# Fetching five gathered tiles row by row from ScalarE's DMA queue in a graph-network kernel

### What does this kernel compute?

```python
h = silu(edge_scalars @ fc_w1 / sqrt(8));  weight = h @ fc_w2 / sqrt(64)       # (E, 192)
sc_s, sc_v = _fctp(xs, xv, node_attr, sc_w0, sc_w1)                            # each node's own part
f_s, f_v = _fctp(xs, xv, node_attr, lin1_w0, lin1_w1)
gs, gv = f_s[edge_src], f_v[edge_src]                                          # gather
edge_feat = concat([gs*ys*w1_, sum(gv*yv)*w4_, gs*yv*w2_, gv*ys*w3_])          # (E, 384)
mid = segment_sum(edge_feat, edge_dst, num_segments=N)                         # scatter-add
conv = concat(_fctp(mid_s, mid_v, node_attr, lin2_w0, lin2_w1))
angle = 0.1 * (mid_s @ lin3_w) / sqrt(96) * node_attr
x = layernorm(x + cos(angle) * concat(sc_s, sc_v) + sin(angle) * conv)
```

### Which lines change?

ScalarE's queue fetches five more tiles (84, 148, 212, 276, 340) row by row. GpSimd no longer gathers them. Their row numbers are loaded to SBUF once; ScalarE loads them into registers 16 at a time, once in four pairs, and issues four row transfers a pair in pairs 2 to 161: two before the copy of `comb_sb` and two before the copy of `f_sb`. VectorE and GpSimd count the waits accordingly.

```diff
+ROWS_A_PAIR = 4
+ACT_PAIRS = P // ROWS_A_PAIR
+ACT_FIRST = 2
+ACT_FETCHED = tuple(2 * (ACT_FIRST + ACT_PAIRS * i + 40) for i in range(5))
...
     def gathered_up_to(pair):
 
-        return 16 * sum(n < edge_tiles and n not in FETCHED
+        return 16 * sum(n < edge_tiles and n not in FETCHED + ACT_FETCHED
...
     def wait_gathered(eng, pair):
...
+        for i, n in enumerate(ACT_FETCHED):
+            if n // 2 == pair:
+                eng.wait_ge(act_fetched[i % 2], (i // 2 + 1) * P * 16)
...
-                if j == 0 or n - 1 in FETCHED:
+                if j == 0 or n - 1 in FETCHED + ACT_FETCHED:
...
-            own = [n for n in range(edge_tiles) if n not in FETCHED]
+            own = [n for n in range(edge_tiles) if n not in FETCHED + ACT_FETCHED]
...
+            act.dma_start(act_rows_sb[:, :, :], act_rows).then_inc(act_rows_in, 16)
+            row_regs = []
+
+            def fetch_rows(k, half):
+
+                i, at = divmod(k - ACT_FIRST, ACT_PAIRS)
+                if k < ACT_FIRST or i >= len(ACT_FETCHED):
+                    return
+                n = ACT_FETCHED[i]
+                g, j = n // 2, n % 2
+                first = at * ROWS_A_PAIR + half * (ROWS_A_PAIR // 2)
+                if first == 0:
+                    if i == 0:
+                        act.wait_ge(act_rows_in, 16)
+                    if g >= X_RING:
+                        act.wait_ge(xt_ready, g - X_RING + 1)
+                        act.wait_ge(q_done, g - X_RING + 1)
+                if first % LOAD_REGS == 0:
+                    q = first // LOAD_REGS
+                    row_regs[:] = nc.values_load_multi_w_load_instructions(
+                        act_rows_sb[q:q + 1, i, :], engines=[mybir.EngineType.Activation],
+                        min_val=0, max_val=NODES - 1, skip_runtime_bounds_check_because="an edge's source is a node of the graph")[1]
+                for p in range(first, first + ROWS_A_PAIR // 2):
+                    act.dma_start(x_sb[p:p + 1, x_slot(g), j * ROWA:(j + 1) * ROWA],
+                                  (xa, x_odd)[j][bass.ds(row_regs[p % LOAD_REGS], 1), :]).then_inc(act_fetched[i % 2], 16)
...
             for k in range(-1, NPAIR + 4):
                 e, d, c, a = k - 4, k - 2, k - 1, k + 1
+                fetch_rows(k, 0)
                 if 0 <= e < NPAIR:
                     copy_combined(2 * e)
...
                     nc.scalar.copy(pt_sb[:, c % 2, :], PT[:, :]).then_inc(pt_copied, 1)
+                fetch_rows(k, 1)
                 if 0 <= k < NPAIR:
                     act.wait_ge(f_ready, k + 1)
```

More of the change, by code:

```diff
@@ L52, in wait, with gnn_program @@
         eng.wait_ge(sem, count)
-def gnn_program(nc, edge_tiles, xa, x_odd, x_last, src, src_rows, dst, dst_rows, ea4, ea8t, constants, acc, out):
+def gnn_program(nc, edge_tiles, xa, x_odd, x_last, src, src_rows, act_rows, dst, dst_rows, ea4, ea8t, constants, acc, out):
     fp32, i32, u16 = mybir.dt.float32, mybir.dt.int32, mybir.dt.uint16
@@ L133, in gnn_program @@
         src_sb = sb("src_sb", [P, NT], i32)
+        act_rows_sb = sb("act_rows_sb", [P // LOAD_REGS, len(ACT_FETCHED), LOAD_REGS], i32)
         row_sb = sb("row_sb", [P, NT], i32)
@@ L209, in gnn_program @@
         fetched = [sem(f"fetched{s}") for s in range(2)]
+        act_fetched = [sem(f"act_fetched{s}") for s in range(2)]
+        act_rows_in = sem("act_rows_in")
         src_in = sem("src_in")
@@ L1053, in layouts @@
         "src_rows": np.ascontiguousarray(src_p.T[list(FETCHED)]),
+        "act_rows": np.ascontiguousarray(src_p.T[list(ACT_FETCHED)].reshape(len(ACT_FETCHED), P // LOAD_REGS, LOAD_REGS).transpose(1, 0, 2)),
         "dst": dst_p,
```

### What did one profiled run look like?

One profiled execution on the slowest core, in us unless ns is written; L12 is line 12 of the kernel. 1 busy time (PEld: TensorE's weight loads), 2 busy tenths in 40 slices (PEclk: granted clock), 3 DMA queues, 4 the chain that ended last, 5 costly groups with the idle time before them and its releaser, 6 DMA issues. The chain is left out here.

```text
span 1556.4 us, 30545 instructions
## 1 busy us (share of the span) xinstructions
PE 1261.2 (81%) x8524; PEld 1112.3 (71%) x8524; DVE 932.2 (60%) x4681; ACT 816.8 (52%) x1877; POOL 1282.4 (82%) x1048
## 2 busy tenths in 40 slices
PE   6999999999999677677768777677776718889884
PEld 5888888888888676666667666666666617777774
DVE  4777777777777444444444443543434508999998
ACT  3666666666666343333334333333433404889886
POOL 7777888878888888888888878887878769999997
PEclk9999999999999888888888887888878969999997
DMA  9993444444444444444444444445444557999984
GB/s 369 387 374 92 72 67 69 67 66 69 68 69 65 62 67 60 58 60 67 61 61 61 69 77 76 59 68 82 76 67 75 86 129 305 384 402 406 407 336 178
DMA packets 116998, 220.68 MB, mean 142 GB/s; under 512 B 17856, under 2 KB 78128, under 8 KB 113504
## 3 DMA queue, kind: packets, MB, share of 16 engines
q0 software_dynamic: 74880, 64.18, 30.5%
q1 hardware_dynamic: 30544, 137.16, 22.7%
q10 hardware_dynamic: 11408, 17.39, 3.9%
HBM read 121.34 MB, written 97.32 MB: 140 GB/s over the span
## 5 line engine op out<-in xcount | busy, mean ns | idle before, releaser
L368 POOL DMA_INDIRECT acc<-shared,row_sb x391 | 621.5, 1589 | 135.5 <-issue 107.7
L759 DVE TENSOR_TENSOR shared<-FPT,shared 128x192 f32<-128x192 f32 x196 | 70.1, 358 | 489.2 <-ACT shared L623 486.4
L522 PE MATMUL XTZ<-constants_sb,x_shared 128*128 128x128 f32 x588 | 120.5, 319 | 200.5 <-DMA x_shared<-x_odd,src_sb 200.1
L355 POOL DMA_INDIRECT x_shared<-xa,src_sb x194 | 197.5, 1018 | 59.7 <-issue 37.2
L355 POOL DMA_INDIRECT x_shared<-x_odd,src_sb x193 | 195.8, 1014 | 58.8 <-issue 37.8
L522 PEld LDWEIGHTS XTZ<-constants_sb,x_shared 128*128 128x128 f32 x588 | 67.9, 154 | 229.3 <-DMA x_shared<-x_odd,src_sb 213.7
L631 ACT COPY shared<-XTZ 128x384 f32<-128x384 f32 x196 | 93.9, 479 | 257.8 <-PE XTZ L522 257.4
L481 PE MATMUL OC<-constants_sb,shared 128*128 128x193 f32 x784 | 224.9, 372 | 0.0
L464 PE MATMUL OC<-shared 128*128 128x161 f32 x784 | 195.6, 334 | 2.8 <-ACT shared L595 2.1
L595 ACT ACTIVATE shared<-OC,is_last 128x161 f32<-128x161 f32 x392 | 155.3, 396 | 65.1 <-PE OC L468 31.1
L468 PE MATMUL OC<-shared 128*128 128x161 f32 x782 | 185.8, 322 | 0.0
(11 more groups left out here) (92 smaller groups left out, 2680.7 us busy)
## 6 DMA issues: line engine op xcount, KB each, us to landing
acc<-xnt_zeros SPq DMA_DIRECT2D x50, 644.0 KB, 6.5
out<-shared SPq DMA_DIRECT2D x97, 320.0 KB, 9.7
shared<-acc SPq DMA_DIRECT2D x13, 2254.0 KB, 15.5
x_shared<-xa SPq DMA_DIRECT2D x12, 2254.0 KB, 10.7
dstrow_sb<-dst_rows ACTq DMA_DIRECT2D x49, 288.0 KB
acc<-shared,row_sb POOLq DMA_INDIRECT x391, 3.5
x_shared<-x_last SPq DMA_DIRECT2D x13, 448.0 KB, 10.6
x_shared<-xa SPq DMA_DIRECT2D x14, 322.0 KB, 3.1
```

The lines of the kernel that those rows point to most:

```text
L355: pool.indirect_dma_start(out=x_sb[:, slot, j * ROWA:(j + 1) * ROWA], out_offset=None, in_=(xa, x_odd)[j], in_offset=bass.IndirectOffsetOn ...
L368: pool.indirect_dma_start(out=acc, out_offset=bass.IndirectOffsetOnAxis(ap=row_sb[:, t:t + 1], axis=0), in_=comb_sb[:, k % RING, j, :], in ...
L522: last = nc.tensor.transpose(XT[:, b * P:(b + 1) * P], x_sb[:, x_slot(a), column:column + P], ident_sb[:, :])
```

### How long did it take before?

| | |
|---|---|
| time, median of 3 (lowest, highest) | 1559.44 us (1556.35, 1560.77) |
| the profiled execution: its time, its span | 1558.31 us, 1556.4 us |
| mean granted TensorE clock | 0.909 of full speed |
| busy: PE, DVE, ACT, POOL | 1261.2, 932.2, 816.8, 1282.4 us |
| the four tiles fetched by SyncE, first issues | 146.7, 315.2, 488.6 and 749.9 us |
| first load of `acc` for the second stage | 1273.8 us |

### Faster or slower?

The edit saved 0.57% of the run time.

| | before | changed |
|---|---|---|
| first measurement: median (lowest, highest) | 1560.11 us (1556.35, 1561.35) | 1552.24 us (1549.69, 1553.59) |
| ratio, 95% interval | | 0.9943 [0.9927, 0.9958] |
| a second one, on another chip | 1559.76 us (1555.35, 1563.38) | 1554.66 us (1550.48, 1558.00) |
| ratio, 95% interval | | 0.9963 [0.9947, 0.9979] |
| profiled execution: its time, its span | 1558.31, 1556.4 us | 1553.59, 1551.3 us |

A forecast was written before the change was run, and what follows sets the result against it. GpSimd's queue was taken to bound the edge stage; five gathers fewer at 1.32 us save 6.6 us, with no cost from ScalarE's rows: 1559.4 - 6.6 = 1552.8 us, predicted as 1553 us, range 1549 to 1562 us.

The forecast's parts named there:

- a busy share of 81%: GpSimd in the edge stage: steady near 81% whether TensorE is full or waits, so GpSimd sets the stage's time.
- a gap of 0.3 us after each transfer: GpSimd's queue in the edge stage: the same 0.3 us gap after each transfer fills the time it isn't busy.
- five gathers at 1.016 us plus 0.306 us of gap: GpSimd's queue: five gathers removed at 5 x 1.32 = 6.6 us, all of it reaching the kernel's end.
- at most 2.4 us for four rows: ScalarE's queue, pairs 2 to 161: added row transfers cost at most 2.4 us for four, from SyncE's 0.60 us a row.
- with nothing hidden: ScalarE's pace if no row issue overlaps a copy: 5.4 us a pair, against 4.8 us before, 3.0 us of them busy.
- this lead: GpSimd starts its scatters about 15 pairs behind ScalarE's copies, so the copies stay ahead.
- the strongest way to the other side: Register loads and issues slow ScalarE and TensorE to 6.7 us a pair; scatters wait; about 1,590 us; slower: 0.15.

### Why was the prediction right?

**The main cause.** The kernel became faster because GpSimd's queue, which sets the end of the edge stage, has five gathers fewer to issue. With the five tiles neither gathered nor fetched the kernel gained 6.6 us (4.5 to 8.4); the change itself gained 8.9 us (6.6 to 11.4) on one chip and 5.8 us (3.3 to 8.3) on another. With the row transfers added to ScalarE's queue and the five gathers kept, nothing was gained (1562.86 against 1559.86 us, ratio 1.001, interval 0.9993 to 1.0028). So the gathers taken out are the gain. The Trainium skill (Perfetto Trace Analysis, DMA Optimizations) says that balancing DMAs over the engines that can issue them may help when descriptor generation binds, with the engine looking busy. These runs agree (GpSimd was 81% busy), and show that what an issue costs the engine it leaves is the gain.

**What bounds the stage.** The prediction read GpSimd as the bound from a busy share of 81% that stayed the same whether TensorE was full or starved, the rest being a gap of 0.3 us after each transfer. That held: in every run that gained, its share was between 79.7 and 82.0% in each 100 us from 200 to 1200 us, while TensorE's between 200 and 300 us went from 100 to 93% (the change) or to 86% (each row transferred twice).

**The size.** The forecast was five gathers at 1.016 us plus 0.306 us of gap, 6.6 us. The run without them measured just that, but with an interval of 4.5 to 8.4 us the exact match is luck; its profiled execution and that of the changed kernel end the edge stage 4.5 and 4.4 us earlier than before. Twenty gathers left out gained 23.1 us (20.6 to 25.7), 1.16 us each and not 1.32: the gathers that stay took 6 ns more each, and the scatters' sum rose by 1.3 us, for reasons that no run shows. The first measurement's 8.9 us is no second effect that the runs confirm; a group of gathers had a mean of 1003 to 1025 ns in these profiles, and 10 ns over 380 of them are 4 us.

**The cost on ScalarE.** The prediction set at most 2.4 us for four rows, and 5.4 us a pair "with nothing hidden". Measured: 5.26 us, from 4.82. The nearness is luck, for 5.4 us was no upper bound. It adds 3.0 us of copies and 2.4 us of rows, and leaves out the time in which ScalarE waits for TensorE between its copies, about 1.8 us a pair (4.8 - 3.0). With that time the same terms give 7.2 us a pair, more than the 6.98 us at which the kernel took 1659 us (each row transferred three times). The waits did not go away: ScalarE waited 1.6 us a pair for TensorE before, and still did in the changed kernel between 200 and 600 us. What kept the pace low is that the rows were cheaper than feared, two in 0.63 us and a register load of 1.3 us in four pairs, some 1.6 us a pair and not 2.4, and that they lay largely under a copy and the wait for TensorE behind it. What isn't hidden comes largely from the load of 16 registers, once in four pairs, which starts the first row 1.3 us later: the next copy then stood idle 1.89 us, not 0.66, and (1.89 - 0.66) / 4 = 0.31 us is most of the 0.44 us a pair (an estimate from one such load).

**Why that cost nothing.** GpSimd needs 5.74 us for two scatters with their 1.41 gathers, and its scatters start far behind the copies, since 120 gathers go first. The prediction put this lead at about 15 pairs; in the changed kernel it was 22 (44 copies of `comb_sb` had begun when the first scatter started at 157.04 us), so the reserve was larger than it said. With each row transferred twice a pair took 5.97 us up to pair 161, and the edge stage of the profiled execution still ended within 0.6 us of where it did with each row once (1269.94 and 1269.39 us). Three transfers a row made it 6.98 us a pair. There GpSimd had caught up with the copies by 545 us, its late scatters started 0.7 to 0.8 us after the end of the copy that they needed, and the kernel took 1659 us (one execution). So the strongest way to the other side, scatters that wait for copies at about 6.7 us a pair, is real. Where between 5.97 and 6.98 us it begins was not measured; the change, at 5.26 us, stays 0.7 us a pair below a pace that cost nothing clear of noise.

**What stays open.** The rows on ScalarE may cost 1 or 2 us. With the gathers kept the ratio gives 1.6 us more (-1.1 to 4.4; the medians differ by 3.0 us), and with each row twice the median lies 1.7 us above the changed kernel's. None of the runs settles it.

### What carries over to other kernels?

Look for the engine whose rate (operations in 100 us) stays the same while the others change from full to starved, and price the change by that engine's operation with its gap. Work may move to an engine even if this slows the pipeline there, as long as it takes no longer for its step than the bound engine does, plus what the head start allows over the stretch. Work that out ahead, with the waits of the receiving engine in the sum, for past it the loss is far larger than the gain (4 rows a pair -6 to -9 us, 8 rows -3 us, 12 rows +99 us in one execution). A higher clock or a busier TensorE says nothing by itself: the clock's mean rose from 0.909 to 0.93 in the run that added the rows, kept the gathers and gained nothing.

### What did the runs show of the hardware?

- GpSimd is not the only way to a gather: a transfer of one row by a register took ScalarE's queue 0.235 us, and the next row's began 0.40 us after it (two in 0.63 us), beside a running copy. That is 128 x 0.40 = 51 us of queue time for a tile that costs GpSimd 1.32 us, and is worth it only on a queue that doesn't set the end. The Trainium skill (GPSIMD Engine Reference, Key points) calls GpSimd the only option for indirect and gather DMAs; of the indirect instruction no run here shows otherwise, but the data can come by another way.
- TensorE's granted clock, with each row transferred twice, was 1.00, its upper level of 2.4 GHz, between 800 and 900 us: TensorE was 84.83 us busy in 100 and waited for ScalarE's copies up to 2.2 us at a time. In the kernel before, between 600 and 700 us, it was 71.72 us busy in 100 and the mean was 0.83, part of the time at the lower level of 1.2 GHz; its waits for gathers were up to 6.4 us long between 600 and 1100 us. Whether the longer waits or the larger idle share lowers the clock these two rows don't tell apart.
- After the last gather two scatters of the kernel before took about 4.3 us, not 3.8, each pair standing idle 0.7 to 0.9 us, mostly until the scatters before it had landed:

```profile
1257.73 1.56 POOL L368 DMA_INDIRECT acc<-shared,row_sb  x1 [0.79 <-DMA acc<-shared,row_sb]
1259.59 1.56 POOL L368 DMA_INDIRECT acc<-shared,row_sb  x1 [0.30 <-issue]
1262.04 1.56 POOL L368 DMA_INDIRECT acc<-shared,row_sb  x1 [0.89 <-DMA acc<-shared,row_sb]
```

So in this last stretch GpSimd's issuing is not all that binds. The fewer gathers only bring it forward: from the start of the last gather to the first load of `acc` it took 49.4 us before, 50.0 us with the change and 50.3 us with twenty gathers left out.
